# A decoder layer on one core: the last step of sixteen layer norms moved from ScalarE to VectorE, with all steps in a new written-out order

## The chip, the core and the metric

The kernel runs on one core of one Trainium2 chip. The metric is device time in microseconds (us), from one launch, the median of several runs. The five engines of the core (TensorE, VectorE, ScalarE, GpSimd and SyncE, in the profile PE, DVE, ACT, POOL and SP) each run their own list of instructions in the order in which the program gives them, and wait for each other through semaphores. TensorE's clock is granted at one of two levels, 1.2 or 2.4 GHz; the profile shows it as 0.5 and 1.0 (PEclk).

## The reference

Eight sequences of 256 rows and 256 columns (f32) go through one decoder layer: gated linear attention with four heads and quantised weights, cross attention with 16 heads over 77 context rows, and a mixture of eight experts (two per row) with a shared expert. Behind each of the three parts stands a residual and a layer norm without weights:

```python
def _layernorm(x, axis=-1, eps=1e-05):
    m = jnp.mean(x, axis=axis, keepdims=True)
    v = jnp.var(x, axis=axis, keepdims=True)
    return (x - m) / jnp.sqrt(v + eps)

x = _layernorm(x + attention(x))
x = _layernorm(x + cross_attention(x, ctx_1024))
x = _layernorm(x + experts(x))
```

(The last three lines tell the order of the parts in short; in the reference they are nested functions.)

## The kernel before, in words

The rows of a sequence lie on 128 partitions in two tiles (NT = 2). The work has three stages.

**First stage: attention and cross attention, sequence by sequence.** For each sequence b of 0 to 7 there are these groups of steps: `quantise` (multiplies by the norm weights on GpSimd at L695, rounding on ScalarE at L1215), `turn` (transposes, L824 on TensorE, copies out of PSUM at L1223 on ScalarE), `project` (the matmuls with the weights), `gates`, `levels` (the recurrence in eight levels; products at L1621 on VectorE), `outputs` (values, rounding, output matmul, residual, layer norm), `cross` (cross attention, residual, layer norm) and `router` (transposes at L1022, scores at L1029). Several sequences are under way at once. Of the eight banks of PSUM, 0 and 1 belong to `levels`, 2 and 3 to `outputs`, 4 and 5 to `turn` and `project`, 6 and 7 to `cross` and `router`. So `cross` of sequence b + 1 begins (transposes at L952 into bank 6) only when `router` of sequence b has read its scores out of bank 7 (step `sub`, L1733), and when the layer norm in `outputs` of b + 1 is done.

**The order is written out.** A table PLAN at the head of the file has, for every engine, group and sequence, a number for each step. `weave` sorts the steps of one engine by these numbers into one list. The numbers are used for that alone: on the chip each engine runs its list in order and waits at semaphores. PLAN also places 324 matmuls on TensorE whose result nobody reads (group `warm`, L771, bank 2). Everything from the second stage on is placed by formulas from PLAN_END on, so it stands behind the steps of the first stage in each list.

**The layer norm.** In `layer_norm` (L1640 to L1648, VectorE), for `outputs` and `cross` alike: statistics of two tiles (L1640, L1642), 1e-5 is added (L1644), ScalarE makes a first 1/sqrt by Ln and Exp (L1363 and L1365 in `cross`, L1325 and L1327 in `outputs`), VectorE improves it in three small steps (`newton`, L1467, L1469, L1471) and makes -mean/std (step `nm`, L1648). ScalarE then computes x * scale + bias in place, one instruction per tile (L1370 in `cross`, L1332 in `outputs`). Steps x0 and x1 of these two groups are what the transposes for the next part wait for.

**Splitting the experts' weights.** 27 blocks of weights (three each for the shared expert and eight experts) are loaded by SyncE once `outputs` of sequence 7 is through. ScalarE copies block q to bf16 (`hi`, L1388), and VectorE (blocks 0 to 6, L1739) or GpSimd (blocks 7 to 26, L726) subtracts that from the original (`lo`). `hi` of block q waits for `lo` of block q - 2, whose place in memory it writes. These steps lie beside `cross` and `router` of sequence 7.

**Second stage: the shared expert**, and beside it the routing on VectorE (L1759 on). It begins with transposes (L1045) behind the last `warm` matmul of TensorE's list; their copy (L1398) is the first step of ScalarE behind block 26 and a table load (L1392). **Third stage: 39 tiles of routed rows**, then the gather, the last residual and the third layer norm. Its last operation is at L1918 already VectorE's subtract and multiply with two scalars per row.

The names and lines that are spoken of:

```python
e.scalar_tensor_tensor(st[2], mv[:, :, 0], -1.0, st[3], ALU.mult, ALU.mult)            # L1648, step nm
e.activation(xi, xi, ACT.Identity, bias=stx[:, 12 + i:13 + i], scale=stx[:, 14 + i:15 + i])  # L1370
w.wait_ge(*(w_v if q - 2 < W_DVE else w_g).at(0, f"lo{q - 2}"))                        # before hi of block q
e.activation(split_of(q, HI), raw_w[q], ACT.Copy)                                      # L1388
```

Of the kernel before, what the change touches and what calls it, by code (L numbers as in the profile page):

```python
# [11 lines left out]
ALU = mybir.AluOpType  # L12
ACT = mybir.ActivationFunctionType
# [57 lines left out]
def bcast(ap, n):  # L71
# [25 lines left out]
        "levels": [[42.23, 59.21, 62.6, 64.91, 69, 70.98, 73.75, 75.15, 76.92],  # L97
# [7 lines left out]
        "outputs": [[78.81, 79.78, 88.14, 88.83, 91.45, 92.32],  # L105
                    [135.54, 137.48, 147.13, 147.83, 148.64, 149.33],
                    [186.6, 187.57, 199.44, 200.36, 201.52, 202.39],
                    [233.97, 235.91, 247.33, 249.19, 249.88, 252.15],
                    [280.85, 283.82, 293.23, 295.09, 297.37, 297.81],
                    [327.14, 330.11, 338.91, 342.63, 343.09, 344.3],  # L110
                    [369.98, 372.83, 381.36, 386.93, 387.39, 388.43],
# [9 lines left out]
        "router": [[152.25, 154.57],  # L121
                   [203.4, 204.72],
                   [258.29, 259.78],
                   [303.06, 304.37],
                   [347.91, 349.36],
                   [391.77, 393.09],
                   [444.44, 445.76],
# [1857 lines left out]
```

## Time and profile before

| | |
|---|---|
| median of 3 runs | 820.33 us (818.26 to 824.62) |
| the profiled execution | 822.25 us |
| its span, first to last instruction | 820.4 us |
| mean granted clock of TensorE | 0.942 |
| busy: PE, DVE, ACT, POOL | 675.2, 476.7, 429.0, 233.4 us |
| first stage ends (first step of the second on ScalarE) | 499.27 us |
| TensorE's last matmul | about 768 us |

The span is 1.85 us shorter than the execution that it belongs to. Times in the trace are microseconds from the first instruction. A row of the timeline has start, duration, engine, line, operation, out<-in by the program's names, shapes and xcount; in brackets the idle time of the engine before it and what ended it. A row that holds several executions has the time from the first's start to the last's end.

### The profile page before, as it was taken

What the parts mean: (1) busy time and instruction counts of PE and PEld (TensorE: products, weight loads), DVE (VectorE), ACT (ScalarE), POOL (GpSimd) and SP (SyncE); (2) the same over time, 40 slices, a digit from 0 to 9 for tenths busy, and PEclk for the clock granted to TensorE, in tenths of its full rate; (3) what the DMA queues carried; (4) which work ended last, traced back from release to release, by engine and by line L of the source; (5) the groups of instructions that cost most, each with busy time, mean ns of one, the idle gap of its engine ahead of it and who ended that gap; (6) DMA issues with size and microseconds to landing.
All of it is one profiled execution on the core that took longest, in us unless ns stands there. A gap on an engine that the chain in (4) does not pass through costs nothing.

```text
span 820.4 us, 19920 instructions
## 1 busy us (share of the span) xinstructions
PE 675.2 (82%) x8014; PEld 446.7 (54%) x8014; DVE 476.7 (58%) x1262; ACT 429.0 (52%) x908; POOL 233.4 (28%) x204
## 2 busy tenths in 40 slices
PE   0259799998999989998989987889899999999300
PEld 0136466656666565655564544668566666666200
DVE  2965777777867777766536235665333333333276
ACT  1467858878595877866345754134244444444200
POOL 4312231304031130001010883067122222222474
PEclk9979789998999999999989999899999999999855
DMA  7082000000000000000008910022111111111253
GB/s 260 0 282 98 1 2 3 2 2 1 3 2 3 2 2 2 2 2 2 2 2 293 373 32 1 1 78 104 58 46 60 59 59 59 59 59 52 65 149 120
DMA packets 39877, 49.30 MB, mean 60 GB/s; under 512 B 5649, under 2 KB 31983, under 8 KB 39788
## 3 DMA queue, kind: packets, MB, share of 16 engines
q1 hardware_dynamic: 34796, 37.51, 13.7%
q0 software_dynamic: 3072, 8.39, 3.2%
q10 hardware_dynamic: 1920, 2.13, 0.8%
q8 instruction: 66, 1.08, 0.6%
q14 instruction: 23, 0.19, 0.1%
HBM read 31.51 MB, written 16.52 MB: 59 GB/s over the span
## 4 chain that ended last, share of the span: by engine, by line
PE 59%; DVE 19%; ACT 11%; DMA 4%; issue 3%; POOL 2%; SPq 1%; ACTq 0%; DVEq 0%; POOLq 0%
PE psum L1115 12%; PE psum L1137 6%; PE psum L771 4%; PE psum L992 4%; PE psum L1075 3%; PE psum L1061 2%; PE psum L971 2%; PE psum L895 2%; PE psum L1125 2%; POOL early L752 2%; PE psum L1014 2%; DVE late L1701 2%; PE psum L958 2%; PE psum L995 2%; PE psum L924 1%
## 5 line engine op out<-in xcount | busy, mean ns | idle before, releaser
L1115 PE MATMUL psum<-early,late 128*128 x468 | 107.4, 379 | 0.7 <-issue 0.6
L771 PE MATMUL psum<-late,ident_bf 125*128 125x512 bf16 x324 | 82.8, 385 | 1.5 <-DVE x L1683 1.5
L742 POOL TENSOR_TENSOR late<-late 128x512 bf16<-128x512 f32 x39 | 42.6, 1091 | 144.0 <-ACT late L1437 144.0
L695 POOL TENSOR_TENSOR early<-x,early 128x512 f32<-128x512 f32 x40 | 52.4, 1329 | 106.6 <-PE psum L824 99.4
L1115 PEld LDWEIGHTS psum<-early,late 128*128 128x128 bf16 x468 | 45.8, 98 | 47.4 <-issue 1.1
L1885 DVE TENSOR_TENSOR late<-late,psum 128x512 f32<-128x512 f32 x39 | 26.9, 690 | 69.4 <-PE psum L1115 66.3
L704 POOL TENSOR_TENSOR early<-early 128x512 f32<-128x512 f32 x16 | 18.6, 1162 | 162.1 <-DVE early L1658 162.1
L1137 PE MATMUL psum<-early,late 128*128 x468 | 57.3, 273 | 0.0
L1437 ACT ACTIVATE late<-late 128x512 bf16<-128x512 f32 x39 | 24.6, 631 | 57.9 <-DVE late L1885 57.9
L1621 DVE TENSOR_TENSOR early<-early 128x512 f32<-128x512 f32 x56 | 41.8, 746 | 16.4 <-PE psum L895 13.6
L1061 PE MATMUL psum<-late,early 128*128 128x256 bf16 x384 | 45.1, 272 | 3.1 <-DVE late L1860 3.1
L771 PEld LDWEIGHTS psum<-late,ident_bf 125*128 125x128 bf16 x324 | 30.0, 99 | 31.8 <-issue 3.3
L726 POOL TENSOR_TENSOR early<-early 128x1024 bf16<-128x1024 f32 x20 | 42.0, 2135 | 18.5 <-ACT early L1388 18.5
L1137 PEld LDWEIGHTS psum<-early,late 128*128 128x128 bf16 x468 | 44.2, 98 | 4.5
L1215 ACT ACTIVATE early<-early,round_c,st 128x256 f32<-128x256 f32 x80 | 42.2, 591 | 6.5 <-DVE st L1556 5.4
L992 PE MATMUL psum<-late 32*77 32x256 f32 x256 | 42.3, 405 | 3.9 <-ACT late L1353 2.7
L735 POOL DMA_INDIRECT x_slots<-x,slot x32 | 31.6, 989 | 47.4 <-DVE late L1831 38.0
L1061 PEld LDWEIGHTS psum<-late,early 128*128 128x128 bf16 x384 | 36.8, 97 | 9.1 <-DVE late L1860 4.2
L1353 ACT ACTIVATE late<-psum 77x512 f32<-77x512 f32 x64 | 34.3, 585 | 13.1 <-PE psum L995 12.9
L1433 ACT ACTIVATE late<-psum 128x512 f32<-128x512 f32 x39 | 23.3, 598 | 33.0 <-PE psum L1115 33.0
L1878 DVE TENSOR_TENSOR late<-psum,late 128x256 bf16<-128x256 f32 x39 | 16.6, 424 | 40.8 <-ACT late L1426 40.8
L895 PEld LDWEIGHTS psum<-early 64*32 64x32 f32 x3072 | 30.9, 105 | 14.0 <-issue 10.8
(276 smaller groups left out, 1493.7 us busy)
## 6 DMA issues: line engine op xcount, KB each, us to landing
x_slots<-zeros SPq DMA_DIRECT2D x1, 4992.0 KB, 22.1
late<-x_slots SPq DMA_DIRECT2D x39, 128.0 KB, 2.2
y_slots<-late SPq DMA_DIRECT2D x39, 128.0 KB, 1.7
early<-in_w1T SPq DMA_DIRECT2D x8, 512.0 KB, 10.4
early<-in_w3T SPq DMA_DIRECT2D x8, 512.0 KB, 10.4
early<-in_w2T SPq DMA_DIRECT2D x8, 512.0 KB, 10.5
x<-in_x SPq DMA_DIRECT2D x8, 256.0 KB, 9.4
out<-late SPq DMA_DIRECT2D x16, 128.0 KB, 2.0
```

Source lines behind the costliest of these rows:

```text
L695: e.tensor_tensor(xn[:, j].rearrange("p (i d) -> p i d", i=NT), x[:, b * NT:(b + 1) * NT, :], bcast(norm_w[:, j], NT), ALU.mult).then_inc( ...
L726: e.tensor_tensor(split_of(q, LO), raw_w[q], split_of(q, HI), ALU.subtract).then_inc(*w_g.of(0, f"lo{q}"))
L742: e.tensor_tensor(tl_r[k % 2], h_r[k % 2], th_r[k % 2], ALU.subtract).then_inc(*th_g.of(k, "lo"))
L771: e.matmul(banks[2], ident_bf[0:KH, :], pick[0:KH].rearrange("p n k -> p (n k)")[:, 0:512], start=True, stop=True)
L895: mm = e.matmul(heads[s0:s0 + 32, hd, to:to + 32], k[r0:r0 + DK, c, at:at + 32], queries[r0:r0 + DK, c, at:at + 32], start=True, stop=True)
L992: e.matmul(banks[6 + k][0:S2, u * L:(u + 1) * L], xkz[32 * g:32 * g + 32, c, b, u, :], xq[32 * g:32 * g + 32, c, :], start=u == 0, stop=False)
L1061: mm = e.matmul(bank[:, 0:CH], w_part(0, k, part, d * F + f * P, P), xx[:, d, :], start=pi == 0 and d == 0, stop=pi == 2 and d == DC - 1)
L1115: mm = e.matmul(bank[:], xx[:, d, :], w_part(expert + 1, half, part, d * F, F), start=pi == 0 and d == 0, stop=pi == 2 and d == DC - 1)
L1137: mm = e.matmul(bank[:, 0:D], hT[:, q, f, :], w_part(expert + 1, 2, part, f * D, D), start=pi == 0 and f == 0, stop=pi == 2 and f == FC - 1)
L1215: e.activation(a, a, ACT.Identity, bias=round_c[:, 0:1], scale=st[:, 20 + 2 * j + i:21 + 2 * j + i]).then_inc(*quant_a.of(b, f"rd{j}{i}"))
L1353: e.activation(pT[:, c, g], banks[6 + g % 2][0:S2, :].rearrange("p (e t) -> p e t", e=2), ACT.Exp).then_inc(*x_a.of(b, f"e{2 * m + u}"))
L1621: e.tensor_tensor(pair, pair, gates_, ALU.mult).then_inc(*lev_v.of(b, f"m{n}"))
```

## The change

Two things. First, the layer norms of `outputs` and `cross` end on VectorE: `nm` and ScalarE's two instructions go, and two `tensor_scalar` (subtract the mean, multiply by 1/std, both scalars per row) take their place. All that waited for ScalarE's x1 waits for VectorE's. Second, every list of PLAN is new. The code:

```diff
-        out_v = steps("out_v", "y0 y1 ms n1 n2 rms mx0 mx1 c c2 rec s2 u r0 r1 b0 a0 b1 a1 ve m1 m2 m3 nm")
-        out_a = steps("out_a", "sq0 sq1 ln rs w0 w1 t0 t1 ln2 rs2 x0 x1")
+        out_v = steps("out_v", "y0 y1 ms n1 n2 rms mx0 mx1 c c2 rec s2 u r0 r1 b0 a0 b1 a1 ve m1 m2 m3 x0 x1")
+        out_a = steps("out_a", "sq0 sq1 ln rs w0 w1 t0 t1 ln2 rs2")
...
             def cross(b):
-                w.wait_ge(*out_a.at(b, "x1"))
+                w.wait_ge(*out_v.at(b, "x1"))
...
             def router(b):
-                w.wait_ge(*x_a.at(b, "x1"))
+                w.wait_ge(*x_v.at(b, "x1"))
...
-                yield
-                w.wait_ge(*x_v.at(b, "nm"))
-                for i in range(NT):
-                    xi = x[:, b * NT + i, :]
-                    e.activation(xi, xi, ACT.Identity, bias=stx[:, 12 + i:13 + i], scale=stx[:, 14 + i:15 + i]).then_inc(*x_a.of(b, f"x{i}"))
...
                 newton(steps_, b, mv[:, :, 1], st[3], st[2], ("m1", "m2", "m3"))
-                e.scalar_tensor_tensor(st[2], mv[:, :, 0], -1.0, st[3], ALU.mult, ALU.mult).then_inc(*steps_.of(b, "nm"))
+                for i in range(NT):
+                    e.tensor_scalar(x[:, b * NT + i, :], x[:, b * NT + i, :], mv[:, i, 0:1], st[3][:, i:i + 1], ALU.subtract, ALU.mult).then_inc(*steps_.of(b, f"x{i}"))
```

The step lists of `cross` change like those of `outputs`, and so do the waits of the scatter on GpSimd and of the shared expert on TensorE.

Of PLAN, the lists that are spoken of below (each row is one sequence, its entries the steps of that group in order; rows of other sequences are left out). ScalarE, `turn` of 3 and `cross` of 1, whose first entry begins its pass:

```diff
-                   [159.28, 159.97, 162.08, 163.85, 164.54],
+                   [139.84, 140.43, 141.24, 142.16, 143.59],
...
-                  [158.38, 171.55, 173.67, 174.15, 176.56, 177.05, 179.38, 179.87, 181.98, 182.47, 186.8, 194.5, 202.17],
+                  [146.9, 160.41, 162.53, 163.02, 165.13, 165.62, 167.88, 168.37, 170.76, 171.25, 177.09, 183.25],
```

VectorE, `gates` of 3, `outputs` of 2 and `cross` of 1 (its last two entries are residual with statistics, and newton with the norm's last step):

```diff
-                  [194.29, 198.18],
+                  [183.13, 189.87],
...
-                    [188.69, 189.55, 193.36, 194.89, 196.75, 202.6, 203.03, 203.54, 206.1],
+                    [171.59, 173.37, 174.9, 176.23, 179.33, 184.95, 186.16, 186.67, 188.65],
...
-                  [161.28, 163.39, 163.78, 165.37, 165.75, 167.47, 167.85, 169.44, 169.83, 170.33, 188.1, 191.38, 197.55],
+                  [149.56, 152, 152.38, 153.98, 154.36, 155.98, 156.71, 158.3, 158.69, 159.19, 178.38, 181.16, 183.73],
```

ScalarE, `cross` of 7 (entry 11, from 0, is Ln and Exp of the norm; entry 12, before alone, the norm's last step), `router` of 7 (copy out, exp) and the 27 `hi`:

```diff
-                  [447.94, 462.16, 464.28, 464.77, 467.18, 467.67, 469.92, 470.41, 472.82, 473.31, 477.64, 484.02, 490.68]],
+                  [437.57, 450.37, 452.49, 452.98, 455.39, 455.88, 458.13, 458.62, 460.74, 461.22, 465.56, 471.72]],
...
-                   [492.89, 495.11]],
+                   [485.19, 488.2]],
-        "weights": [449.04, 450, 454.73, 456.71, 458.67, 462.44, 465.26, 466.22, 468.15, 470.9, 471.86, 474.19, 476.41, 478.81, 480.84, 483.06, 485.28, 487.5, 489.71, 491.93, 494.15, 496.37, 498.59, 500.8, 503.02, 505.24, 507.46],
+        "weights": [438.07, 439.03, 444.36, 446.34, 448.31, 451.15, 453.47, 454.43, 456.37, 459.11, 461.71, 462.67, 472.06, 473.02, 475.35, 477.57, 479.79, 482.01, 484.23, 486.45, 488.67, 490.88, 493.1, 495.32, 497.54, 499.76, 501.98],
```

GpSimd, the addition of a bias to x in `cross` of 7, and the `lo` of blocks 7 to 26:

```diff
-                  [448.62]],
-        "weights": [467.35, 469.57, 472.03, 474.25, 476.47, 478.68, 480.9, 483.12, 485.34, 487.56, 489.77, 491.99, 494.21, 496.43, 498.65, 500.86, 503.08, 505.3, 507.52, 509.74],
+                  [462.46]],
+        "weights": [455.56, 457.78, 460.24, 463.65, 465.87, 473.19, 475.41, 477.63, 479.85, 482.07, 484.29, 486.51, 488.73, 490.94, 493.16, 495.38, 497.6, 499.82, 502.04, 504.26],
...
-PLAN_END = 510.7
+PLAN_END = 505.3
```

Of the 324 `warm` matmuls, 70 stand behind the last scores (L1029 of sequence 7) before; after, 72 stand there and eight more among the first transposes and matmuls of the second stage (five before the second L1045 group, three before the first L1061).

## Rows read from the trace of the kernel before

**Rows 1.** The page: span, and the chain that ended last by engine.

```profile
span 820.4 us, 19920 instructions
...
PE 59%; DVE 19%; ACT 11%; DMA 4%; issue 3%; POOL 2%; SPq 1%; ACTq 0%; DVEq 0%; POOLq 0%
```

**Rows 2.** Line 952: duration min/median/max in ns, first and last start in us.

```profile
L952 PE MATMUL psum<-ident,x x32: 272/273/421, 104.9 to 436.3; 128*128 128x128 f32 x32
```

**Rows 3.** Windows, one per pass of 0 to 6: length, each engine's busy time, clock, DMA.

```profile
104.90:154.70 49.80, 47.17 (x801) 31.13 (x800) 37.14 (x108) 36.80 (x82) 10.85 (x9) 0.98 0.01 2
154.70:208.50 53.80, 48.33 (x819) 32.64 (x813) 40.27 (x115) 41.44 (x93) 13.56 (x12) 0.94 0.01 2
208.50:256.70 48.20, 46.43 (x802) 30.35 (x803) 37.19 (x112) 35.03 (x78) 10.22 (x8) 1.00 0.01 2
256.70:303.60 46.90, 42.85 (x729) 28.66 (x730) 35.73 (x105) 35.48 (x79) 10.19 (x8) 1.00 0.01 2
303.60:348.10 44.50, 42.52 (x729) 28.38 (x729) 33.67 (x106) 34.67 (x75) 3.65 (x3) 1.00 0.01 2
348.10:391.40 43.30, 39.69 (x640) 25.95 (x640) 27.13 (x86) 26.50 (x57) 3.27 (x3) 1.00 0.01 2
391.40:436.00 44.60, 40.37 (x514) 25.43 (x502) 21.51 (x66) 18.45 (x41) 3.27 (x3) 0.92 0.03 8
```

**Rows 4.** Timeline, end of pass 6 and start of pass 7.

```profile
431.68 0.16 DVE L1648 SCALAR_TENSOR_TENSOR stx<-stx 128x2 f32<-128x2 f32 x1
431.88 1.09 ACT L1370 ACTIVATE x<-x,stx 128x256 f32<-128x256 f32 x2 [1.01 <-DVE stx L1648]
433.02 0.44 PE L1022 MATMUL psum<-ident,x 128*128 128x128 f32 x2
...
435.67 0.17 DVE L1733 TENSOR_TENSOR lg<-psum,lg_max 128x16 f32<-128x16 f32 x1
435.99 0.63 PE L952 MATMUL psum<-ident,x 128*128 128x128 f32 x4
```

**Rows 5.** Timeline of VectorE in the final layer norm: four of line 1918.

```profile
785.31 1.38 DVE L1918 TENSOR_SCALAR late<-late,stf 128x256 f32<-128x256 f32 x4
```

**Rows 6.** Timeline, the norm at the end of pass 1.

```profile
193.88 0.20 ACT L1365 ACTIVATE stx<-stx 128x2 f32<-128x2 f32 x1
...
198.72 1.31 DVE L1677 TENSOR_SCALAR st<-st,w_unit 128x2 f32<-128x2 f32 x1
...
200.51 0.16 DVE L1648 SCALAR_TENSOR_TENSOR stx<-stx 128x2 f32<-128x2 f32 x1
...
202.29 1.08 ACT L1370 ACTIVATE x<-x,stx 128x256 f32<-128x256 f32 x2
```

**Rows 7.** ScalarE's groups of lines, 104 to 392 us: busy us, mean ns of one.

```profile
L1223 ACT ACTIVATE early<-psum,unround_c 128x512 bf16<-128x512 f32 x30 | 19.5, 680 | 8.8 <-PE psum L824 8.7
```

**Rows 8.** Timeline, the norm at the end of pass 7 and GpSimd beside it.

```profile
459.01 20.93 POOL L726 TENSOR_TENSOR early<-early 128x1024 bf16<-128x1024 f32 x10 [0.21 <-ACT early L1388]
...
470.64 0.99 DVE L1644 TENSOR_SCALAR stx<-stx 128x2 f32<-128x2 f32 x1
...
471.91 0.20 ACT L1365 ACTIVATE stx<-stx 128x2 f32<-128x2 f32 x1
...
477.92 2.04 DVE L1648 SCALAR_TENSOR_TENSOR stx<-stx 128x2 f32<-128x2 f32 x1
```

**Rows 9.** Timeline, from the last scores to the second stage.

```profile
482.12 16.76 POOL L726 TENSOR_TENSOR early<-early 128x1024 bf16<-128x1024 f32 x8 [2.17 <-ACT early L1388]
...
483.53 15.27 PE L771 MATMUL psum<-late,ident_bf 125*128 125x512 bf16 x70
...
494.72 1.06 ACT L1388 ACTIVATE early<-early 128x1024 bf16<-128x1024 f32 x1 [1.03 <-POOL early L726]
495.80 1.28 ACT L1392 ACT_TABLE_LOAD   x1
499.27 0.60 ACT L1398 ACTIVATE late<-psum 128x512 bf16<-128x512 f32 x1 [2.19 <-PE psum L1045]
```

More of the change, by code:

```diff
@@ L89 @@
-        "project": [[37.04, 37.22, 38.1, 38.97, 39.83, 40.78, 41.64, 44.76, 46.6],
[7 rows of a table removed]
-        "levels": [[42.23, 59.21, 62.6, 64.91, 69, 70.98, 73.75, 75.15, 76.92],
[7 rows of a table removed]
[L105 to L111, printed above, removed]
-                    [417.05, 422.21, 438.65, 439.56, 440.61, 441.53]],
@@ L113 @@
[L113 removed]
[7 rows of a table removed]
[L121 to L127, printed above, removed]
[L128 to L129 removed]
[24 rows of a table removed]
+        "context": [52.86, 55.11, 59.15, 60.28, 64.68, 67.05, 70.28, 72.28, 79.68, 80.1],
@@ new lines @@
+        "project": [[41.93, 42.8, 43.3, 43.66, 44.52, 46.07, 47.98, 50.54],
[7 rows of a table added]
+        "gates": [[53.07, 56.03],
+                  [96.36, 99.03],
+                  [134.37, 139.31],
+                  [178.25, 183.85],
+                  [219.5, 228.96],
+                  [269.02, 275.55],
+                  [317.6, 323.58],
+                  [362.09, 368.05]],
+        "levels": [[72.49, 73.05, 74.78, 76.27],
+                   [117.92, 118.48, 120.74, 124.12],
+                   [163.51, 166.11, 167.39, 169.27],
+                   [203.74, 204.3, 206.43, 208.84],
+                   [252.8, 253.36, 254.64, 257.34],
+                   [302.69, 303.25, 305.97, 308.42],
+                   [347.59, 348.15, 350.23, 352.81],
+                   [388.28, 388.84, 391.57, 394.13]],
@@ new lines @@
+        "project": [[40.28, 46.69, 47.18, 49.08, 50.02],
+                    [76.56, 86.73, 87.23, 89.12, 93.45],
+                    [109.7, 116.14, 116.63, 118.53, 123.83],
+                    [146.7, 163.35, 164.52, 167.01, 167.67],
+                    [190.5, 206.28, 206.77, 208.67, 209.33],
+                    [241.92, 253.55, 256.45, 258.35, 259.01],
+                    [288.98, 293.25, 296.01, 304.44, 306.57],
+                    [334.25, 342.77, 343.26, 350.84, 351.49]],
+        "gates": [[55.02, 56.69],
+                  [98.32, 99.7],
+                  [138.26, 140.86],
+                  [183.13, 189.87],
+                  [221.46, 229.62],
+                  [274.84, 276.22],
+                  [320.41, 324.25],
+                  [364.91, 368.72]],
@@ new lines @@
+        "levels": [[45.75, 59.36, 60.3, 62.11, 62.91, 64.89, 65.63, 67.26, 67.96, 69.57, 70.25, 72.49, 74.78],
[7 rows of a table added]
+        "outputs": [[78.11, 81.61, 83.14, 83.82, 85.93, 90.78, 91.69, 92.19, 94.1],
[7 rows of a table added]
+        "cross": [[101.42, 103.54, 103.92, 106.19, 106.57, 108.58, 109.31, 110.9, 111.29, 112.72, 133.51, 136.29, 138.85],
[7 rows of a table added]
+        "router": [[144.94],
+                   [188.35],
+                   [241.27],
+                   [288.33],
+                   [333.61],
+                   [377.5],
+                   [436.47],
+                   [487.79]],
@@ new lines @@
+                     [269.5, 278.85, 282.28, 283.63, 284.82]],
+        "outputs": [[78.91, 82.41],
+                    [127.52, 129.3],
+                    [172.4, 174.17],
+                    [211.47, 214.85],
+                    [260.96, 264.36],
+                    [311.82, 315.48],
+                    [356.08, 359.74],
+                    [400.19, 406.95]],
+        "cross": [[98.86],
+                  [147.58],
+                  [192.84],
+                  [243.79],
+                  [290.32],
+                  [335.38],
+                  [379.27],
+                  [462.46]],
```

172 lines of the change are left out of this document (62 added, 110 removed), and 194 rows, old and new, of the table PLAN.

## The prediction

> **What bounds the kernel now.** The page first: a span of 820.4 us, and a chain that ended last which lies to 59% on TensorE and to 30% on VectorE and ScalarE [rows 1]. So no engine alone sets the time; the order of the waits does. The change touches the first stage, and there the eye falls on one resource: `cross` and `router` hold banks 6 and 7 from the transposes at L952 to the reading of the scores at L1733. The first of these passes starts at 104.9 us and the last one's transposes run at 436 us [rows 2]. At the seam between passes 6 and 7 the scores are read until 435.84 and the next transposes start at 435.99 [rows 4]: the passes stand back to back, so the first stage is a start of 104.9 us, eight passes and an end. The windows cut at the passes give their lengths, 49.8, 53.8, 48.2, 46.9, 44.5, 43.3 and 44.6 us for passes 0 to 6, with ScalarE busy 36.8, 41.4, 35.0, 35.5 and 34.7 us and VectorE 37.1, 40.3, 37.2, 35.7 and 33.7 us in the first five [rows 3]. In these five the engines carry other sequences' work as well, and a pass is long where both carry much (pass 1). In passes 5 and 6 there is little of that left, and the chain's own length remains.
>
> The end is another chain. From 483.53 us TensorE runs 70 unused matmuls for 15.27 us; ScalarE makes its last weight block at 494.72, loads a table to 497.08 and starts the second stage at 499.27 [rows 9].
>
> **The norm itself.** On the path from newton to the transposes, before: `nm` starts at 431.68, ScalarE's pair runs from 431.88 for 1.09 us, TensorE starts at 433.02, in all 1.34 us [rows 4]. After: two instructions like those of L1918, of which four take 1.38 us in the final norm with the same shape and scalars [rows 5]; two are then about 0.72 us, and with the same step of 0.05 to TensorE 0.77. **Each norm on the path gains 0.55 us.** Per norm ScalarE loses 1.09 us of work and VectorE gains some 0.55 (0.72 less the 0.16 of `nm`); per pass with its two norms that is -2.2 and +1.1.
>
> **The start.** The norm of `outputs` 0 stands ahead of pass 0: -0.55. That is all that I book; the steps ahead of pass 0 are nearly the same set in both orders (one rounding step enters), in another sequence, and a shift of 2 us either way stays open.
>
> **Passes 0 to 4.** Here the new order matters. Reading both lists of each engine, I counted which steps lie between the first steps of one pass and the next. Few cross over. Of ScalarE's, pass 0 takes from pass 1 all five copies of `turn` 3, 0.68 us each [rows 7], and some short ones, net +4.4 us; pass 1 loses these and three steps of `project` 4, 6.7 in all; passes 2, 3 and 4 change by +1.1, +0.6 and -0.8. Of VectorE's the changes are +1.9, -5.6, +1.3, -1.3 and +1.3. What a step costs is its mean in the trace. With the norms, ScalarE is then busy 39.0, 32.5, 33.9, 33.9 and 31.7 us and VectorE 40.1, 35.8, 39.6, 35.5 and 36.1.
>
> What length follows? Before, a pass was 12.0 us longer than ScalarE's busy time in the mean of the five (9.8 to 13.2), and 11.8 longer than VectorE's (10.8 to 13.5), from [rows 3]. The one rule gives 51.0, 44.5, 45.9, 45.9 and 43.7, together 231.0 against 243.2: -12.2 us. The other gives 51.9, 47.6, 51.4, 47.3 and 47.9, together 246.1: +2.9. These are my two ends. Both fit the trace about equally, so I take the mean, 238.6: **-4.6 us**. Pass 1 checks it. Its norm had its 1/sqrt at 194.08, but `nm` started only at 200.51 and ScalarE's pair at 202.29 [rows 6]. Undisturbed, the wait and three newton steps like `nm`, 0.2 apart, take 0.8 and the hop from `nm` to ScalarE 0.2 [rows 4], so 7.2 us were lost, because VectorE's list has three steps of `outputs` 2 (L1677 is one that took 1.31), one of `levels` and one of `gates` ahead of newton. In the new list only the step of `gates` 3 stands there. 53.8 - 7.2 is 46.6, and the mean above says 46.0. The cover that could go is the norm of `outputs` 2, for which pass 2 also waits; its quantising steps now lie ahead of pass 1's residual, so it moves forward too.
>
> **Passes 5 and 6** keep their steps but for two short ones: -0.55 each, **-1.1**. The front in all: -0.55 - 4.6 - 1.1 = -6.25.
>
> **The end.** In pass 7 before, the 1/sqrt was ready at 472.11 and the second stage began on ScalarE 27.2 us later [rows 8, 9]. GpSimd ran through: ten blocks from 459.01 in 20.93 us, then eight in 16.76, 2.09 each. In the new lists ScalarE's copy of block 12 stands right behind the norm's Ln and Exp, where before blocks 12 to 15 stood ahead of them. GpSimd, which now also adds the bias behind block 9, is out of work some 4 us before the norm (blocks 9 to 11 and the bias of 1.1 us from 459.01 end about 466.4; the statistics come at 470.6), and it goes on only when block 12 is copied. From the 1/sqrt on: 1.06 for that copy, 13 blocks (12 to 24) at 2.09, 1.06 for block 26, 1.28 for the table, with hops some 30.9 us, 3.7 more than now. TensorE's way is shorter: the transposed copy for the scores now stands behind block 18 (1.06 + 5 x 2.09 + 1.06), then 0.6 for the copy (as at 499.27), about 1 for the scores and 72 matmuls at 0.218, 29.9. Against this, VectorE's L1644 of 0.99 us [rows 8] falls to the 0.17 of its kind, -0.8. Three unused matmuls (0.65) now stand ahead of the first shared ones, of which I count +0.4; the five ahead of them fall into TensorE's wait for the first copy. **Sum +3.3**, with 0 and +4.5 as ends. The norm of pass 7 itself becomes quick (below) and gives nothing, as its scores wait for ScalarE's list.
>
> The new waits (scatter, shared expert, scores on VectorE's x1) replace waits on ScalarE's at the same places; behind them stands what stood there.
>
> **A rule of the skill, weighed.** `nm` in pass 7 took 2.04 us, in pass 6 0.16, for the same shape; it ended as GpSimd's block did [rows 4, 8]. So VectorE's small steps between operands in SBUF wait for a running GpSimd multiply. The Trainium skill, page "SBUF — State Buffer", section "Who interferes with whom", says this of instructions with two SBUF inputs and of `tensor_scalar` in its two-port modes, while ScalarE waits for nobody. It speaks against the change: the 8 to 12 GpSimd steps of passes 0 to 3 (10.2 to 13.6 us each [rows 3]) can now meet x0 and x1 as well. In pass 7 the new order has GpSimd idle. Elsewhere a meeting costs one GpSimd multiply. By this rule the time goes to the third rival.
>
> **Sum.** 822.25 - 6.25 + 3.3 = 819.3 us for the profiled execution. That one stood 1.92 above the median of 820.33, so **817.3 us** as a median, 0.4% faster. About 1% (8.2 us) is what a measurement here can tell from no change.
>
> **The rivals.**
> 1. *ScalarE's relief counts in full.* The passes follow ScalarE: -12.2 - 1.65 + 3.3 = -10.6, 809.8 us. For it: the two longest passes are those where ScalarE is busiest. Against it: passes 0 and 2 fit VectorE as well.
> 2. *The end costs nothing*, because GpSimd is kept fed after all: -6.25, 814.1 us. For it: TensorE's 70 idle matmuls were the later of the two arms before. Against it: the list has no block between.
> 3. *Slower: VectorE becomes the bound.* Passes 0 to 4 follow VectorE, which gets 1.1 us a pass and meets GpSimd's multiplies with two more steps a norm: +2.9 - 1.65 + 3.3 = +4.55, 824.9 us. It decides as soon as the front gains less than the 3.3 us that the end costs. For it: by the counts above VectorE is the busier engine in all five passes of the new lists. Against it: pass 1's loss of 7.2 us has a named cause that is gone.
>
> **Chances.** Forecast 0.42, rivals 0.26, 0.12 and 0.20. Each has some 4 us of spread from the open start and the passes. Faster by over 1% (below 812.1): 0.7 of the first rival, 0.3 of the second, a tenth of the forecast, 0.26. Slower by over 1% (above 828.5): a quarter of the third and little else, 0.06. Within 1%: 0.68. The range runs from below the first rival's centre to just above the third's: 806 to 826; the forecast's own is 813 to 822.
>
> **What would show it.** Right: x0 and x1 take about 0.35 each and the scores' transposes follow newton by 0.8 us; pass 1 near 46; GpSimd idle before the norm of pass 7, then 15 blocks on end; the second stage some 31 us behind that 1/sqrt and near 496 us. Wrong: passes 0 to 4 sum to less than 234 or more than 243; newton or x0 of over 1 us in more than a few passes; pass 6 far from 44, since `outputs` 7 is interwoven otherwise there.

## The result, and the profile after

The changed kernel takes **828.79 us** (median of 14 runs, 827.51 to 832.02), the kernel before in the same comparison 822.3 us. The ratio is **1.0075**, with a 95% interval of 1.0046 to 1.0103: slower, by less than one per cent. Forecast were 817.3 us and a range of 806 to 826; the time lies outside, on the other side of no change. The profiled execution took 828.35 us.

The page of the changed kernel, span and chain by engine [rows 1]:

```profile
span 826.6 us, 19907 instructions
...
PE 60%; DVE 19%; ACT 10%; issue 4%; POOL 3%; DMA 3%; ACTq 0%; DVEq 0%; POOLq 0%
```

The span grew by 6.2 us and the chain's shares moved by a point at most: shares don't say where it went. The starts of the passes do. Line 952 (duration min/median/max in ns, first and last start) and the windows of passes 0 to 6, columns as in [rows 3]:

```profile
L952 PE MATMUL psum<-ident,x x32: 271/273/473, 100.4 to 436.2; 128*128 128x128 f32 x32
```

```profile
100.40:156.60 56.20, 52.10 (x820) 34.15 (x821) 42.54 (x117) 41.20 (x90) 15.61 (x12) 0.93 0.01 2
156.60:204.00 47.40, 43.27 (x667) 28.34 (x665) 36.83 (x104) 33.68 (x74) 9.65 (x8) 1.00 0.01 2
204.00:252.20 48.20, 45.42 (x802) 29.71 (x803) 39.86 (x113) 33.68 (x75) 9.70 (x8) 1.00 0.01 2
252.20:301.30 49.10, 44.75 (x734) 30.05 (x735) 40.49 (x111) 34.28 (x75) 9.61 (x8) 0.97 0.01 2
301.30:346.30 45.00, 42.56 (x726) 30.35 (x725) 35.87 (x110) 32.27 (x68) 3.27 (x3) 0.96 0.01 2
346.30:391.50 45.20, 41.21 (x711) 27.12 (x712) 30.23 (x94) 25.02 (x54) 3.27 (x3) 1.00 0.01 2
391.50:435.80 44.30, 37.68 (x552) 25.05 (x552) 23.64 (x69) 15.86 (x37) 3.27 (x3) 0.92 0.03 5
```

Pass 0 starts 4.5 us earlier than in [rows 2] and pass 1 lost 6.4 us, but pass 0 got 6.4 longer, passes 3 and 5 by some 2 each: pass 7 starts at 435.8 us, before at 436.0. **So the front gained 0.2 us, where 6.25 were forecast.** The second stage starts at 504.99 us instead of 499.27: **the end costs 5.9 us, where 3.3 were forecast** (0.4 of these for what comes behind). From there on the two are within 0.5 us.

The norm itself does what was expected. End of pass 6 [rows 4], and the two groups of the new instruction [rows 5] with durations min/median/max:

```profile
431.19 0.73 DVE L1639 TENSOR_SCALAR x<-x,stx 128x256 f32<-128x256 f32 x2
...
432.05 0.60 PE L1022 MATMUL psum<-ident,x 128*128 128x128 f32 x4
...
435.52 0.17 DVE L1724 TENSOR_TENSOR lg<-psum,lg_max 128x16 f32<-128x16 f32 x1
...
435.84 0.63 PE L952 MATMUL psum<-ident,x 128*128 128x128 f32 x4
```

```profile
L1639 DVE TENSOR_SCALAR x<-x,st x16: 403/412/1389, 99.6 to 434.6; 128x256 f32<-128x256 f32 x16
L1639 DVE TENSOR_SCALAR x<-x,stx x16: 406/414/1452, 146.8 to 472.0; 128x256 f32<-128x256 f32 x16
```

From 431.19 to the transposes are 0.86 us, before 1.34. The maxima tell of the other side: some of the 32 take 1.4 us. The norm of pass 1 [rows 6] shows one:

```profile
195.00 0.20 ACT L1360 ACTIVATE stx<-stx 128x2 f32<-128x2 f32 x1
...
195.82 1.78 DVE L1639 TENSOR_SCALAR x<-x,stx 128x256 f32<-128x256 f32 x2
...
196.18 1.27 POOL L695 TENSOR_TENSOR early<-x,early 128x512 f32<-128x512 f32 x1 [3.66 <-PE psum L824]
...
197.66 0.66 PE L1022 MATMUL psum<-ident,x 128*128 128x128 f32 x4
```

The old stall of 7.2 us behind the 1/sqrt is gone as forecast, but the second instruction (196.15 to 197.60) runs beside GpSimd's multiply and ends 0.15 us behind it. The end of the first stage [rows 8, 9], by GpSimd, ScalarE and TensorE:

```profile
462.21 4.23 POOL L726 TENSOR_TENSOR early<-early 128x1024 bf16<-128x1024 f32 x2
472.10 4.40 POOL L726 TENSOR_TENSOR early<-early 128x1024 bf16<-128x1024 f32 x2 [5.66 <-ACT early L1378]
```

```profile
470.98 1.99 ACT L1378 ACTIVATE early<-early 128x1024 bf16<-128x1024 f32 x2
...
483.81 0.58 ACT L1366 ACTIVATE x2T<-psum 128x512 f32<-128x512 f32 x1
...
500.53 1.28 ACT L1382 ACT_TABLE_LOAD   x1
504.99 0.60 ACT L1388 ACTIVATE late<-psum 128x512 bf16<-128x512 f32 x1 [3.18 <-PE psum L1045]
```

```profile
484.44 1.88 PE L1029 MATMUL psum<-gateT,x2T 128*128 128x8 f32 x8 [5.17 <-ACT x2T L1366]
486.17 18.35 PE L771 MATMUL psum<-late,ident_bf 125*128 125x512 bf16 x72
504.36 0.60 PE L1045 MATMUL psum<-ident,x 128*128 128x128 f32 x4
```

GpSimd is idle for 5.66 us, as forecast, and ScalarE is ready at 501.81. But it waits 3.18 us more for TensorE, which stood idle for 5.17 us ahead of the scores; its granted clock was 0.5, the lower of its two levels (1.2 GHz), from 481.3 to 491.5, so that the 72 unused matmuls took 18.35 us. Before, 70 took 15.27 [rows 9].

### The profile page after: what moved, and what is told of

Same layout as the page of the kernel before. It is cut to its first block, busy times and chain, and to the rows that moved or that the text cites. A ratio compares the mean times of both kernels' runs of the same rounds, so it can differ in the third digit from the quotient of the medians.

```text
span 826.6 us, 19907 instructions
## 1 busy us (share of the span) xinstructions
PE 674.4 (82%) x8014; PEld 449.3 (54%) x8014; DVE 486.8 (59%) x1278; ACT 413.1 (50%) x876; POOL 232.2 (28%) x204
## 4 chain that ended last, share of the span: by engine, by line
PE 60%; DVE 19%; ACT 10%; issue 4%; POOL 3%; DMA 3%; ACTq 0%; DVEq 0%; POOLq 0%
PE psum L1115 12%; PE psum L1137 6%; PE psum L771 5%; PE psum L992 4%; PE psum L895 3%; PE psum L1075 3%; PE psum L1061 3%; PE psum L971 2%; PE psum L1125 2%; POOL early L752 2%; PE psum L958 2%; PE psum L995 2%; PE psum L924 2%; PE psum L1014 2%; DVE x L1639 1%
## 5 line engine op out<-in xcount | busy, mean ns | idle before, releaser
L771 PE MATMUL psum<-late,ident_bf 125*128 125x512 bf16 x324 | 86.7, 399 | 5.8 <-DVE x L1674 5.8
L742 POOL TENSOR_TENSOR late<-late 128x512 bf16<-128x512 f32 x39 | 42.5, 1090 | 144.8 <-ACT late L1427 144.8
L1115 PEld LDWEIGHTS psum<-early,late 128*128 128x128 bf16 x468 | 45.8, 98 | 47.8 <-issue 1.7
L704 POOL TENSOR_TENSOR early<-early 128x512 f32<-128x512 f32 x16 | 17.4, 1090 | 162.5 <-DVE early L1649 162.5
L1611 DVE TENSOR_TENSOR early<-early 128x512 f32<-128x512 f32 x56 | 44.8, 799 | 17.7 <-PE psum L895 13.9
L726 POOL TENSOR_TENSOR early<-early 128x1024 bf16<-128x1024 f32 x20 | 42.1, 2139 | 46.2 <-ACT early L1378 46.2
L1061 PE MATMUL psum<-late,early 128*128 128x256 bf16 x384 | 45.1, 272 | 3.1 <-DVE late L1851 3.1
L735 POOL DMA_INDIRECT x_slots<-x,slot x32 | 31.5, 985 | 48.6 <-DVE late L1822 39.2
L824 PE MATMUL psum<-ident,early 128*128 128x128 f32 x160 | 28.4, 318 | 18.4 <-ACT early L1215 11.7
L1061 PEld LDWEIGHTS psum<-late,early 128*128 128x128 bf16 x384 | 36.8, 97 | 9.3 <-DVE late L1851 4.2
L992 PE MATMUL psum<-late 32*77 32x256 f32 x256 | 38.6, 391 | 2.2 <-ACT late L1348 1.0
L895 PEld LDWEIGHTS psum<-early 64*32 64x32 f32 x3072 | 31.0, 106 | 15.9 <-issue 8.2
```

The lines of the kernel that those rows point to most:

```text
L726: e.tensor_tensor(split_of(q, LO), raw_w[q], split_of(q, HI), ALU.subtract).then_inc(*w_g.of(0, f"lo{q}"))
L735: e.indirect_dma_start(xs, bass.IndirectOffsetOnAxis(slot[k][:, i:i + 1], 0), x[:, i, :], None).then_inc(scattered, 16)
L742: e.tensor_tensor(tl_r[k % 2], h_r[k % 2], th_r[k % 2], ALU.subtract).then_inc(*th_g.of(k, "lo"))
L771: e.matmul(banks[2], ident_bf[0:KH, :], pick[0:KH].rearrange("p n k -> p (n k)")[:, 0:512], start=True, stop=True)
L895: mm = e.matmul(heads[s0:s0 + 32, hd, to:to + 32], k[r0:r0 + DK, c, at:at + 32], queries[r0:r0 + DK, c, at:at + 32], start=True, stop=True)
L992: e.matmul(banks[6 + k][0:S2, u * L:(u + 1) * L], xkz[32 * g:32 * g + 32, c, b, u, :], xq[32 * g:32 * g + 32, c, :], start=u == 0, stop=False)
```

## The experiments

Lengths of passes 0 to 6 in the profile of each kernel, cut like the windows above, with the start of pass 0 ("start") and the time from the start of pass 7 to the second stage on ScalarE ("end"). The kernel before was timed anew with each group of experiments, with medians of 822.3 to 823.9 us, and the ratios are to these; so a difference of two medians of the table is good to some 1.5 us:

| kernel | start | 0 | 1 | 2 | 3 | 4 | 5 | 6 | end | median us |
|---|---|---|---|---|---|---|---|---|---|---|
| before | 104.9 | 49.8 | 53.8 | 48.2 | 46.9 | 44.5 | 43.3 | 44.6 | 63.3 | 822.3 |
| after | 100.4 | 56.2 | 47.4 | 48.2 | 49.1 | 45.0 | 45.2 | 44.3 | 69.2 | 828.8 |
| norm alone | 106.0 | 49.6 | 56.1 | 49.3 | 48.0 | 46.8 | 44.6 | 43.8 | 66.1 | 834.3 |
| order alone | 101.5 | 53.2 | 49.8 | 50.7 | 55.5 | 48.1 | 46.2 | 46.5 | 69.2 | 843.4 |
| warm gap | 101.4 | 55.9 | 47.3 | 48.3 | 48.8 | 45.0 | 45.3 | 44.3 | 65.9 | 826.8 |
| three blocks | 101.5 | 53.9 | 47.1 | 48.3 | 48.9 | 45.1 | 45.3 | 47.8 | 67.2 | 827.7 |
| VectorE pad | 100.5 | 56.4 | 47.5 | 49.0 | 48.9 | 45.4 | 47.5 | 47.9 | 69.2 | 835.6 |
| ScalarE pad | 101.1 | 54.6 | 48.6 | 48.9 | 49.9 | 46.2 | 46.9 | 49.6 | 71.6 | 839.6 |
| after, no multiply | 100.2 | 53.3 | 46.2 | 47.3 | 47.2 | 45.0 | 45.2 | 44.4 | 69.2 | 822.9 |
| before, no multiply | 104.1 | 48.9 | 51.1 | 47.7 | 45.6 | 44.6 | 44.9 | 44.5 | 63.3 | 822.4 |
| two blocks | 100.7 | 54.2 | 47.2 | 48.3 | 48.8 | 45.5 | 46.0 | 46.9 | 63.4 | 824.1 |
| after, filled | 100.3 | 54.1 | 47.1 | 48.3 | 48.9 | 45.1 | 45.3 | 42.6 | 65.0 | 821.5 |
| before, filled | 104.8 | 49.8 | 53.8 | 48.2 | 46.9 | 44.6 | 43.3 | 44.7 | 60.5 | 820.0 |
| copy first | 104.0 | 49.3 | 53.6 | 52.0 | 49.2 | 47.6 | 44.5 | 46.1 | 64.4 | 834.0 |

**Norm alone.** The code of the change with PLAN of before; ScalarE's lists lose the entry of the pair (sequence 1 of `cross` as the pattern):

```diff
-                  [158.38, 171.55, 173.67, 174.15, 176.56, 177.05, 179.38, 179.87, 181.98, 182.47, 186.8, 194.5, 202.17],
+                  [158.38, 171.55, 173.67, 174.15, 176.56, 177.05, 179.38, 179.87, 181.98, 182.47, 186.8, 194.5],
```

> The order of before, with the norm's last step on VectorE (x0 and x1 stand where nm stood, ScalarE's pair is gone). Theory: the new order is what costs time, and the operation by itself gains 0.55 us on each norm that the path goes through. Then pass 0 starts near 104.4 us instead of 104.9, the passes 0 to 6 take 331.1 - 7 x 0.55 = 327 us or a little less, the end behind pass 7's 1/sqrt stays at 27 us, and the whole is 4 to 7 us faster than before (ratio 0.992 to 0.995). Rival: the operation itself costs, because its two small instructions wait for GpSimd's multiplies of the quantising (1.4 us each time). Then passes 0 to 3 are together longer than before by 2 us or more and the ratio is 1.002 or more.

834.3 us, ratio 1.0138 (1.0102 to 1.0175): my theory falls, and the rival's numbers are met (passes 0 to 3 are 4.3 us longer), but not by its reason: in these passes none of x0 and x1 met a multiply (one did ahead of pass 0). Part of the loss is the lower clock (0.91 for 0.94 in pass 1). The end is 2.8 us longer too, and there the rival's reason does hold: in pass 7 x0 and x1 ran beside GpSimd's blocks and took 2.18 and 2.20 us instead of 0.41. In the passes before, what a norm gains is lost right behind it. VectorE in pass 2 of this kernel, and TensorE beside it:

```profile
255.46 0.73 DVE L1639 TENSOR_SCALAR x<-x,stx 128x256 f32<-128x256 f32 x2
...
256.70 0.73 DVE L1639 TENSOR_SCALAR x<-x,st 128x256 f32<-128x256 f32 x2
257.35 0.69 DVE L1611 TENSOR_TENSOR early<-early 128x512 f32<-128x512 f32 x1
...
258.15 0.43 DVE L1623 COPY_PREDICATED early<-early,psum 128x256 f32<-128x256 int8 x1
...
```

```profile
258.64 0.76 PE L895 MATMUL psum<-early 64*32 64x32 f32 x64 [1.73 <-DVE early L1623]
...
259.33 1.06 PE L1029 MATMUL psum<-gateT,x2T 128*128 128x8 f32 x8
```

Two norms now stand one behind the other on VectorE, where ScalarE did the second half of both before. The level step L1611 to L1623 comes later, TensorE's list has the levels' matmuls (L895) ahead of the scores (L1029), and the scores run 1.78 us behind the end of the copy that they need (256.95 + 0.60); in the kernel before it was 0.06. So the norm's path got shorter and the seam longer.

**Order alone.** The new PLAN with `nm` and ScalarE's pair; the pair's entry is VectorE's last one of the same norm + 1.5 (again `cross` of 1):

```diff
-                  [146.9, 160.41, 162.53, 163.02, 165.13, 165.62, 167.88, 168.37, 170.76, 171.25, 177.09, 183.25],
+                  [146.9, 160.41, 162.53, 163.02, 165.13, 165.62, 167.88, 168.37, 170.76, 171.25, 177.09, 183.25, 185.23],
```

> The new order, with nm on VectorE and the pair on ScalarE as before; ScalarE's pair stands 1.5 plan microseconds behind VectorE's step of the same norm. Theory: the new order costs and the operation gains, so this is the slowest of all: the front 4 us behind after (passes 0 to 6 about 339 us against 335.4), the end as late as in after or later (second stage 33 us or more behind pass 7's 1/sqrt), 832 us, a ratio of 1.010 to 1.014. Rival: the new order is neutral or good and the operation is what costs. Then this kernel has passes of 331 us or less and a ratio of 1.005 or less, carried by the end alone.

843.4 us, 1.0246 (1.0213 to 1.028): the theory's sign, and twice its size; against the changed kernel every pass but 0 is longer, with a lower clock in some (0.90 in pass 3, 0.85 in pass 6). In the new order VectorE's operation saves some 14 us (843.4 to 828.8); in the old one it costs some 11 (822.8 to 834.3). **An order fits one set of steps, and neither half of this change has a price of its own.** The place of the pair was my choice; a better one may cost less.

**Warm gap.** The new PLAN with 24 more `warm` entries between the last transposes (479.02) and scores (485.84):

```diff
         "warm": [62.82,
...
+                 480, 480.2, 480.4, 480.6,
...
+                 484.2, 484.4, 484.6,
```

> The changed kernel with 24 more unused matmuls between the transposes for the scores of pass 7 and those scores, where TensorE stood idle for 5.2 us and its granted clock then fell to 0.5; the 72 behind the scores stay. Theory: that cold stretch made the scores (1.88 us) and the 72 matmuls (18.35 us) late, and they, not ScalarE's list, ended the first stage. Then the clock stays at 1.0 there, the scores take about 1 us and the 72 about 15.4, and the second stage starts on ScalarE at about 502 us, where ScalarE itself was ready at 501.8 in the changed kernel: 3 us less than its 505.0, and the whole 3 us less. Rival: ScalarE and GpSimd set that moment and TensorE only follows. Then it stays at 505 and the time is that of the changed kernel.

As expected, on TensorE and ScalarE:

```profile
484.80 1.06 PE L1029 MATMUL psum<-gateT,x2T 128*128 128x8 f32 x8
485.71 15.70 PE L771 MATMUL psum<-late,ident_bf 125*128 125x512 bf16 x72
...
```

```profile
500.92 1.28 ACT L1382 ACT_TABLE_LOAD   x1
502.21 0.60 ACT L1388 ACTIVATE late<-psum 128x512 bf16<-128x512 f32 x1
```

ScalarE no longer waits: the end is 3.3 us shorter, the median 2.0 (3 were expected). TensorE's clock is 1.00 from 478.5 to 501.3. So TensorE, late by the half clock, had been the later arm.

**Three blocks** and **two blocks**: ScalarE's copies of blocks 12 to 14, or of 12 and 13 alone, ahead of the Ln of pass 7 (471.72):

```diff
-        "weights": [..., 461.71, 462.67, 472.06, 473.02, 475.35, 477.57, ...],
+        "weights": [..., 461.71, 462.67, 470.0, 470.2, 470.4, 477.57, ...],
```

> The changed kernel with ScalarE's copies of weight blocks 12, 13 and 14 ahead of the Ln and Exp of pass 7's norm instead of behind them, so that GpSimd does not run out of blocks. Theory: GpSimd's 5.7 us of idleness goes, its last block and ScalarE's list end 4 to 6 us earlier, TensorE's copy for the scores comes near 479 us, TensorE is idle for less than 2 us ahead of the scores, and the second stage starts at 498 to 500 us instead of 505: 5 to 7 us less than the changed kernel, about the time of before. Rival: what GpSimd gains is lost on VectorE, whose small steps of the norm (three of newton, x0, x1) now each wait for a running block of 2.09 us: up to 10 us on the way to the scores, and the second stage stays at 503 us or later.

It came out as the rival said. With three, GpSimd ran through and held VectorE's norm; its steps in this kernel:

```profile
473.59 1.57 DVE L1457 TENSOR_TENSOR stx<-stx 128x2 f32<-128x2 f32 x1 [0.51 <-ACT stx L1360]
475.19 2.05 DVE L1459 SCALAR_TENSOR_TENSOR stx<-stx 128x2 f32<-128x2 f32 x1
477.28 2.05 DVE L1461 SCALAR_TENSOR_TENSOR stx<-stx 128x2 f32<-128x2 f32 x1
479.37 4.31 DVE L1639 TENSOR_SCALAR x<-x,stx 128x256 f32<-128x256 f32 x2
```

They end at 483.68, 10.1 us behind the 1/sqrt instead of 1.3. Hence two blocks, so that GpSimd is done as the statistics are:

> The changed kernel with only two of ScalarE's block copies, 12 and 13, ahead of the Ln and Exp of pass 7's norm (the run with three, 12 to 14, kept GpSimd running through the norm's small steps on VectorE, which were held for 10 us). Theory: two blocks keep GpSimd busy until about 470.6 us, just when the statistics are done; the norm stays quick (1.3 us behind its 1/sqrt), GpSimd is idle for some 1.6 us instead of 5.7, ScalarE's list ends 4 us earlier (near 497.7), its copy for the scores comes near 479.7, TensorE stays at full clock there, and the second stage starts 62 to 63 us behind the start of pass 7 instead of 69.2, as in the kernel before (63.3). The whole is 5.5 to 7 us less than the changed kernel. Rival: the end's loss is in the norm and the scores rather than in the feeding of GpSimd; then the second stage stays 66 us or more behind the start of pass 7.

TensorE and ScalarE:

```profile
483.16 17.39 PE L771 MATMUL psum<-late,ident_bf 125*128 125x512 bf16 x72
...
```

```profile
501.02 0.60 ACT L1388 ACTIVATE late<-psum 128x512 bf16<-128x512 f32 x1 [1.39 <-PE psum L1045]
```

The end is 63.4 us, before 63.3: 5.7 us are back, though x1 met one block and the norm took 3.3 us. The clock did not stay up: it was 0.91 from 482.2 to 500.4, the 72 took 17.39 us, and ScalarE still waited 1.39 us for TensorE. The median fell by 4.7 us (5.5 to 7 were expected) to a ratio of 1.0016 (0.9992 to 1.0041). In this execution pass 6 took 46.9 us at a clock of 0.85, 2.6 more than in the changed kernel with the same steps.

**The pads.** Unread work behind each norm, on VectorE or on ScalarE:

```diff
+                e.bn_stats(pad[:, n:n + 6], norm_w[:, 0])
```

```diff
+                for i in range(NT):
+                    e.activation(pad[:, i], norm_w[:, 0], ACT.Identity, bias=unround_c[:, 0:1], scale=unround_c[:, 0:1])
```

> The changed kernel with one more VectorE instruction of 0.41 us (statistics of a constant tile, result unread) right behind the last step of each of the 16 norms; nothing waits for it. It is 6.6 us of work in all, and none of it lies on the way from a norm to the transposes. Theory: behind a norm VectorE itself is what the next step waits for (statistics of the next norm, or the level step that stands ahead of the scores in TensorE's list), so passes 0 to 6 get longer by 4 to 6 us and the whole by as much (ratio to the changed kernel about 1.006). Rival: VectorE has slack there and the passes hang on ScalarE or TensorE. Then the passes grow by less than 1.5 us.

> The changed kernel with ScalarE's old work put back as unread work: two activations of a constant 128x256 tile (about 0.54 us each) behind the Exp of each of the 16 norms; nothing waits for them. Theory: ScalarE's relief of 2.2 us a pass was worth little, since VectorE's list sets the seams; 17 us of work put back cost passes 0 to 6 under 3 us. Rival: the passes follow ScalarE's busy time, as one of the two rules of the prediction had it. Then passes 0 to 4 grow by 10 us and more (five times 2.2).

Passes 1 to 4, where the clock hardly differs (but for pass 1 with ScalarE's pads, 0.96 for 1.00), took 189.7 us in the changed kernel, 190.8 with VectorE's pads (8 times 0.41, 3.3 us of work) and 193.6 with ScalarE's (8 times 1.09, 8.7 us). **There a microsecond more on either engine costs 0.3 to 0.45**, not 0 and not 1. This is one profile each; four other profiles with the same steps in these passes took 189.4 to 189.8 us. Over the whole kernel the pads cost more: 6.8 us for the 6.6 of VectorE's 16, and 10.8 for the 17.4 of ScalarE's. Both expectations were off. ScalarE's pads cost passes 0 to 4 only 2.3 us, far from the rival's 10, but 0 to 6 grew by 9.3, where under 3 were expected. VectorE's cost 7.2 us up to pass 7, but 5.9 of it in passes 5 and 6. There the clocks fell, from 1.00 and 0.92 to 0.96 and 0.82 with VectorE's pads and to 0.96 and 0.79 with ScalarE's. Pass 6 took 46.9 and 47.8 us without any pad too (two and three blocks), so this part is no clear price of the pads.

**No multiply.** GpSimd's multiplies of sequences 3 to 7 left out, in both kernels:

```diff
+                    if b >= 3:
+                        e.memset(pad[:, 8 * b + j:8 * b + j + 1], 0.0).then_inc(*quant_g.of(b, f"xn{j}"))
+                        continue
```

> The changed kernel without GpSimd's multiplies by the norm weights for sequences 3 to 7 (25 steps of about 1.3 us; a one-column memset gives the signal, and the readers read x itself). The quantised values of these sequences are thus without the weights. Theory A: VectorE's steps that were held by these multiplies (six of the 32 new instructions by 1 us each, and the steps around them) are what ate the expected gain; then passes 0 to 3 together lose 5 us or more, most of it in pass 0 (56.2) and pass 3 (49.1). Theory B: the in-order lists at the seams ate it; then passes 0 to 3 together change by less than 2 us.

> The kernel before with the same multiplies of sequences 3 to 7 left out. Theory A (the collisions are a cost of the new instructions): the passes 0 to 3 here gain clearly less than in the changed kernel with the same edit, below 2 us, apart from pass 1, where three steps of the quantising held newton for 2 us. Theory B: it gains as much as the changed kernel does, so that the collisions are no reason for the difference between the two.

The result lies between the two theories. Passes 0 to 3 lose 6.9 us in the changed kernel (2.9 in pass 0, 1.9 in pass 3) and 5.4 before, of which 2.7 in pass 1; without pass 1 it is 5.7 against 2.7. So by these profiles the collisions are an old cost that the change moved and raised by 1.5 us. That size is not shown, for it is less than the 2 us by which pass 0 of the new order differs between executions (below). VectorE's busy time in passes 0 to 4 says it more clearly: without the multiplies it falls by 18.0 us in the changed kernel (195.6 to 177.6) and by 12.5 before (184.0 to 171.5). The medians speak for more: without the multiplies the two kernels are alike (822.9 and 822.4 us, ratios 1.0004 and 1.0006), though the end still costs 5.9 us more in one of them. But the clock moved too: the mean granted clock of all runs rose from 0.933 to 0.936 in the changed kernel and fell from 0.942 to 0.936 before. So how much of the slowdown hangs on the multiplies stays open.

**Filled.** A second kind of unused matmul, into a bank that is free behind the last `levels`, in TensorE's gaps of pass 6. In the changed kernel with two blocks 12 of them; in the kernel before six, five more `warm`, and 12 fewer `warm` behind the last scores:

```diff
+            def fill():
+                for _ in plan["fill"]:
+                    yield
+                    w.wait_ge(*lev_a.at(B - 1, "off"))
+                    e.matmul(banks[0], ident_bf[0:KH, :], pick[0:KH].rearrange("p n k -> p (n k)")[:, 0:512], start=True, stop=True)
```

> As the run with two blocks, and 12 unused matmuls into a free bank of PSUM in TensorE's gaps of pass 6 (2, 3, 5 and 2 of them ahead of the last two groups of cross products, the sums and the output), where the granted clock fell to 0.5 at 28.4 us into the pass. Theory: the clock stays up, exp to output product takes 8.6 us instead of 10.1, pass 6 takes 42.5 to 43 us instead of 44.3, and the whole is 1.5 to 2 us under the run with two blocks. Rival: the added matmuls stand in TensorE's way and the clock falls elsewhere; then pass 6 stays at 44 us or more.

> The kernel before, with 5 unused matmuls and 6 into a free bank in TensorE's gaps of pass 6 (ahead of three groups of cross products and the sums), and 12 fewer behind the last scores. Theory: pass 6 lost 2.7 us to a stretch at half clock (411.0 to 417.8 us) and now takes about 42 us; behind the last scores TensorE is done 2.6 us earlier, and ScalarE, ready at 497.1, starts the second stage 61 us behind the start of pass 7 instead of 63.3. Together 3 to 5 us faster than before, a ratio of 0.994 to 0.996: faster than both kernels. Rival: the half clock comes back in other places (the stretches move from run to run), and the gain is under 1.5 us.

The window of pass 6 in the changed kernel, filled:

```profile
389.10:431.70 42.60, 36.99 (x564) 24.35 (x565) 23.60 (x69) 15.78 (x37) 3.27 (x3) 1.00 0.03 5
```

The clock is 1.00 and the pass 42.6 us, as expected; the median is 821.5 us, the same as before (ratio 0.9991, 0.9967 to 1.0014). So the loss of the change is made up by two entries of PLAN and 12 unused matmuls. Before, filled, is half a hit: the half clock only moved within pass 6, which stayed at 44.7 us. But the shorter tail works:

```profile
482.12 12.68 PE L771 MATMUL psum<-late,ident_bf 125*128 125x512 bf16 x58
...
```

```profile
495.29 1.28 ACT L1398 ACT_TABLE_LOAD   x1
496.58 0.60 ACT L1404 ACTIVATE late<-psum 128x512 bf16<-128x512 f32 x1
```

The second stage follows the table load at once. 820.0 us, ratio 0.9966 (0.994 to 0.9993): faster than both kernels, by a little. The changed kernel, filled and with a shorter tail, was not tried.

**Copy first.** Norm alone, with the next norm's Ln behind ScalarE's copy for the scores in passes 3 to 6 (the entry of sequence 6 as the pattern):

```diff
-            [371.93, 375.59, 377.4, 380.51, 382.62, 383.32, 387.59, 391.9],
+            [371.93, 375.59, 377.4, 380.51, 382.62, 383.32, 387.59, 392.46],
```

> The order of before with the norm on VectorE, as the run with the norm alone, but in passes 3 to 6 ScalarE's copy for the scores stands ahead of the Ln and Exp of the next sequence's norm instead of behind them. Theory: there the norm's gain was given back because VectorE, longer by 0.57 us in the norm, comes later to the statistics for which that Ln waits, and the copy stands behind it: transposes to copy took 1.2 to 1.5 us instead of 0.6. Now the copy follows at 0.6, and passes 3 to 6 are together 1.6 to 2.8 us shorter than in that run (183.2). Rival: the Ln is only shifted and the start of the next pass waits for the norm behind it instead; then they stay within 1 us of 183.2.

Neither: passes 3 to 6 take 187.4 us, 4.2 more than in norm alone, where the theory had 1.6 to 2.8 less and the rival the same within 1. Passes 3, 4 and 6 had clocks of 0.95, 0.95 and 0.89 (1.00, 0.96 and 0.96 in norm alone), which hides what the edit alone does there. Pass 5 ran at 1.00 in both and took 44.5 us for 44.6, as the rival had it. There the copy does follow the transposes at once (396.68) and the scores run 0.8 us earlier than in norm alone, but `sub` comes no earlier: its last step is 3.55 us behind the start of the transposes, in norm alone 3.54. VectorE at the end of pass 5:

```profile
397.49 0.42 DVE L1614 TENSOR_TENSOR early<-early 128x256 f32<-128x256 f32 x1
397.83 0.15 DVE L1457 TENSOR_TENSOR st<-st 128x2 f32<-128x2 f32 x1
...
398.41 0.74 DVE L1639 TENSOR_SCALAR x<-x,st 128x256 f32<-128x256 f32 x2
399.06 0.43 DVE L1623 COPY_PREDICATED early<-early,psum 128x256 f32<-128x256 int8 x1
399.39 0.17 DVE L1722 TENSOR_REDUCE lg_max<-psum 128x2 f32<-128x16 f32 x1
...
399.60 0.17 DVE L1724 TENSOR_TENSOR lg<-psum,lg_max 128x16 f32<-128x16 f32 x1
```

No row has idle time in brackets: the scores are ready at 398.39 and wait for VectorE to get through a norm and a level step. **At this seam VectorE's own list is the path**, and the norm's two instructions lie in it.

## Why the prediction was wrong

**The norm.** Right: 0.73 us for x0 and x1 (0.72 said), 0.48 gained on the way to the transposes (0.55 said). That the gain reaches the end of the seam was not: at the two seams shown above (pass 2 of norm alone, pass 5 of copy first) VectorE's next steps come later by what it took over.

**The start.** -0.55 was said, with 2 either way; it is -4.5, in all kernels of the new order (-3.4 to -4.7). It brings nothing: pass 1 also needs the norm of `outputs` 1, which ended at 154.8 us, before at 154.6. That coupling stood in the text about the kernel and not in the sum. In the changed kernel pass 1 even starts 1.8 us behind that norm (before 0.1): four unused matmuls stand ahead of it in TensorE's list, and at a clock of 0.50 they took 1.92 us; in the changed kernel, filled, they took 1.03 at 1.00.

**Passes 0 to 4: the step that failed first.** -4.6 was said; measured were 245.9 against 243.2, +2.7. The forecast was the mean of two rules, so it let the passes follow half of each engine's change in busy time. What failed is the count of that busy time. It said -12.4 us for ScalarE and +3.1 for VectorE; the windows show -8.3 (183.4 to 175.1) and +11.6 (184.0 to 195.6), with VectorE at 40.5 for 35.5 in pass 3 and at 42.5 for 40.1 in pass 0. As an estimate from the windows without multiplies (171.5 and 177.6), 6.1 of the 11.6 are VectorE's own steps; in the other 5.5 its instructions are held beside GpSimd's multiplies, for which the sum had nothing and only the third rival a place. Why ScalarE's count was 4.1 us off was not looked into. With the measured busy times the same mean gives 244.8 us, with 47.2, 48.7, 49.3 and 46.0 for passes 1 to 4 (measured 47.4, 48.2, 49.1 and 45.0). The pads' 0.3 to 0.45 lie near the half that the mean assumes. But the mean is no law for other orders: by it passes 0 to 4 of norm alone would take 241.1 us and those of order alone 244.9; they took 249.8 and 257.3.

VectorE's rule gave nearly the right sum, 246.1, by lengths (51.9, 47.6, 51.4, 47.3, 47.9) that are off by up to 4.3 us: that was luck. Pass 1 came near its forecast, 47.4 for 46.0; the wait that was named for it is gone. The surplus lies in pass 0 and pass 3 (56.2 for 51.45, 49.1 for 46.6). In pass 0 some 2 us are a matter of the execution and its clock, among them the four unused matmuls above: the new front runs this pass in 53.9 to 54.6 us in four profiles and in 55.9 to 56.4 in three; two blocks and after, filled, had a clock of 0.96 and 0.97 there, the changed kernel 0.93. In pass 3 the multiplies cost 1.9, and VectorE has 111 instructions for 105, among them a level step that my count had elsewhere.

**Passes 5 and 6.** "keep their steps but for two short ones" was wrong for pass 5: TensorE has 711 matmuls there for 640 and VectorE 94 instructions for 86. One more level step of sequence 7 lies in it; 45.2 us for 42.75. That this step costs the difference was not tried apart.

**The end.** ScalarE's arm was right: ready at 501.81, 30.7 us behind the 1/sqrt (471.07), for 30.9 said. TensorE's was put at 29.9 with 72 matmuls at 0.218 us and took 33.3, because the wait for the copy was taken as idle time that costs nothing: behind it the 72 ran partly at half clock. Warm gap gives this part back. Two blocks bring the end back to the 63.3 us of before, though TensorE still ran the 72 at a clock of 0.91.

**The rule on GpSimd and VectorE.** It held: x0 and x1 met multiplies, six of 32 took 1.36 to 1.45 us. The Trainium skill, page "SBUF — State Buffer", section "Who interferes with whom", says that a VectorE instruction with two SBUF inputs contends with a GpSimd instruction that reads SBUF. The trace of three blocks agrees, with 2.05 us for newton's steps of 0.16 beside running blocks. The third rival, which rested on it, came nearest (824.9 us), but its reason is shown only in part: VectorE is the busier engine in all five passes and the multiplies hold it longer than before, but what that costs is not settled, and the end's 5.9 us stood in this rival as 3.3 too.

**Sum.** Front -6.25 said, -0.2 found; end +3.3 said, +5.9 found; 0.5 behind it. 819.3 + 6.05 + 2.6 + 0.5 is 828.45, for 828.35 in the profiled execution. Filled, the changed kernel starts pass 7 at 431.7 us: of the 6.05 us that its front lacked, 3.8 go with the lower clock in passes 0 and 6 (56.2 for 54.1, 44.3 for 42.6). Such stretches are in the kernel before too, so this is no price of the change alone. How the rest shares between collisions, level steps and VectorE's list at the seams is open.

## What to carry to other kernels

Where engines run fixed lists, moving a step to a faster engine is worth what the joins behind it allow: look at what stands next in the list of the engine that gets the work, and who waits for that. A rule fitted to busy times is no better than the busy times put into it, and those must include the time in which another engine holds an instruction; such a rule held here for one order and failed by 9 and 12 us for two others. And an idle stretch of TensorE ahead of a long row of matmuls has a price, so count what the row takes at the lower clock before calling the wait free.

## What was not expected of the hardware

- The half clock moves between executions of the same steps: pass 6 of the new order took 44.3, 44.3, 46.9 and 47.8 us in four profiles, 42.6 once its gaps were filled.
- Filling gaps is no sure cure: in the kernel before, filled, pass 6 went from a clock of 0.92 to 0.96 and stayed as long, as the lower clock now fell on the output product (10.7 us from exp to its end, for 8.6).
- 24 unused matmuls put into a gap made the whole 2.0 us faster, three copies put a little too early cost the norm 8.8 us.
